# Layer 0's attention probabilities transposed by DMA in 16-bit planes instead of on TensorE

## The chip, the cores and the metric

The kernel runs as one program on one core of a Trainium2 chip. What is measured is the time of one execution on the device, in microseconds (us). Each core has five engines that this case speaks of by short names: PE is TensorE (matrix products; PEld is its weight load), DVE is VectorE, ACT is ScalarE, POOL is GpSimd, and SP issues DMAs. Every engine works through its own instructions in a fixed order and waits on semaphores for the others.

## The reference, cut to what matters

Four transformer layers run one after the other on `x` (32 x 112 x 256, float32), with the context `ctx` (32 x 375 x 256). Layers 0 and 2 have only attention onto the context; layers 1 and 3 have attention of the tokens among themselves and then onto the context. Layer 0, which the change is about, is this, with 16 heads of 64 for the queries and 4 for keys and values:

```python
xn, kvn = rmsnorm(x, gq), rmsnorm(kv, gkv)
q = (xn @ wq.T).reshape(B, S, HKV, R, HD)        # R = 4 query heads on each key head
k = (kvn @ wk.T).reshape(B, T, HKV, HD)
v = (kvn @ wv.T).reshape(B, T, HKV, HD)
scores = einsum('bsgrd,btgd->bgrst', q, k) / sqrt(HD)
probs = softmax(scores, axis=-1)                  # 112 x 375 for each batch entry and head
out = einsum('bgrst,btgd->bsgrd', probs, v)
return x + out.reshape(B, S, H * HD) @ wo.T
```

Layer 2 has 16 key and value heads, and a feed-forward part behind the attention. All is float32 but layer 1's quantised attention.

## The kernel before

Two batch entries make a stream, so each layer has 16 streams. A head of one batch entry is a unit (its scores are 112 x 375), two units are a pair, and four pairs (8 heads) are an octet. So a stream has 4 octets or 16 pairs, and layer 0 has 256 pairs and 512 units.

A pair goes through these steps, each on its engine. PE multiplies queries with keys (`tensor_scores`, L1366). DVE takes the row maximum (L1698). ACT takes the exponential and the row sum into the tile `e` (L1563). DVE inverts the sum (L1705), and POOL multiplies `e` by it (weigh, L1964). The probabilities then lie with the queries on the partitions, while the product with the values needs the keys there. So they are transposed, and the kernel has two ways to do it:

- In layers 0 and 3 PE transposes (a turn, L1380): three blocks of 125 keys for each unit, into one of four PSUM banks (`ring`), from where DVE (L1784) or ACT (L1603) copies them into `probs`.
- In layer 2 (`WORDS = (2,)`) a DMA transposes. It handles 16-bit elements, so DVE (L1730) or POOL (L1946) first splits each float32 word into a low and a high half (`halves`, three buffers), SP issues one transposing DMA for the pair (a flip, L1996) into one of two `planes`, and DVE (L1734) or ACT (L1537) merges the two planes into `probs`. A flip waits until the merge of the pair two before it has emptied its plane.

The product of an octet's probabilities with the values (pv) is L1411 in layer 0 and L1418 in layer 2. All products with weights are L1437; their results leave PSUM by copies on DVE or ACT.

The score tile has four banks, one for each unit. With a layer in `QUADS = (0, 2, 3)` PE computes the scores of two pairs in one go, when the exponentials of the two pairs before have freed all four banks.

The order on each engine is computed before the launch. `Plan` lists all steps with an engine (V for DVE, A for ACT, VA for whichever is free first, G, T, D), a cost and a due position; `arrange` then plays them through, gives each free engine the open step with the earliest position, and so fixes the five orders and who does each VA step. A change of a cost or a position therefore reorders every engine.

Of the kernel before, what the change touches and what calls it, by code (L numbers as in the profile page):

```python
# [15 lines left out]
P = 128  # L16
# [14 lines left out]
WORDS = (2,)  # L31
SPLIT_BY = ("V", "G")
# [8 lines left out]
QUADS = (0, 2, 3)  # L41
# [134 lines left out]
class Plan:  # L176
# [34 lines left out]
    def place_attention(self):  # L211
# [20 lines left out]
        self.ones = [p for p in self.pairs if p.octet.layer == 1]  # L232
        self.nth_of_one = {p: i for i, p in enumerate(self.ones)}
# [9 lines left out]
    def halves_before(self, p):  # L243

        i = self.nth_halved[p]
        found = [self.halved[i - SPLITS]] if i >= SPLITS else []
        if p in [h for h in self.halved if h.octet.layer > 1][:SPLITS]:
            found = found + self.ones[-STEPSLOTS:]
        return found

    def steps_before(self, p):

        i = self.nth_of_one[p]
        if i >= STEPSLOTS:
            return [self.ones[i - STEPSLOTS]]
        return [h for h in self.halved if h.octet.layer == 0][-SPLITS:]
# [51 lines left out]
    def wide(self, layer, s):  # L308
# [6 lines left out]
        self.row(e + 3.5, e + 4.6, [("o", layer, s, 0, m, "V") for m in range(KC)])  # L315
# [98 lines left out]
    def list_steps(self):  # L414
        for p in self.pairs:
# [78 lines left out]
    def before(self, kind, x):  # L494
# [12 lines left out]
        elif kind == "exp":  # L507
            yield "max", x
            if x.index >= ES // 2:
                if self.pairs[x.index - ES // 2].octet.layer == 1:  # L510
                    yield "eight", self.pairs[x.index - ES // 2]
                elif self.in_words(self.pairs[x.index - ES // 2].octet):
                    yield "split", self.pairs[x.index - ES // 2]
                else:
                    for u in self.pairs[x.index - ES // 2].units:
                        yield "job", self.turn_of[u]
        elif kind == "eight":
            yield "weigh", x
            for p in self.steps_before(x):
                yield "flip", p  # L520
        elif kind == "split":
            yield "weigh", x
            for p in self.halves_before(x):
                yield "flip", p
# [4 lines left out]
        elif kind == "flip" and self.in_words(x.octet):  # L529
            yield "split", x  # L530
# [371 lines left out]
def four_layers(nc, x_in, ctx_in, w_in, v_in, c_in, causal_in, out):  # L902
    plan = Plan()
    with ExitStack() as stack:
# [3 lines left out]
        def sem(name):  # L908
# [24 lines left out]
        halves = sb("halves", [P, SPLITS, 4 * CHUNKS * P], U16)  # L933
        steps = halves[:, :, :].rearrange("p a n -> p (a n)")[:, 0:STEPSLOTS * 8 * P].bitcast(BF16).rearrange(
            "p (a n) -> p a n", a=STEPSLOTS)
# [63 lines left out]
        halved = {"V": sem("halved_v"), "G": sem("halved_g")}  # L999
# [114 lines left out]
        def steps_of(p):  # L1114

            runs = 4 if is_own(p.octet) else CHUNKS
            return steps[0:S, plan.nth_of_one[p] % STEPSLOTS, 0:2 * runs * P]

        def halves_of(p):

            return halves[0:S, plan.nth_halved[p] % SPLITS, :]
# [10 lines left out]
        def split(eng, wait, p):  # L1132
# [5 lines left out]
            return [(to[:, h, :, 0:T], src[:, h, :, :]) for h in range(2)]  # L1138
# [358 lines left out]
        def scalar_program(act):  # L1497
# [6 lines left out]
            for kind, x_ in plan.order["A"]:  # L1504
# [38 lines left out]
        def scalar_exp(wait, p):  # L1543
            o = p.octet
            wait.wait_ge(maxed, nth["max", p])
            if p.index >= ES // 2:
# [3 lines left out]
                elif plan.in_words(before.octet):  # L1550
                    wait.wait_ge(halved[plan.split_by[before]], nth["split", before])
# [135 lines left out]
        def vector_program(dve):  # L1687
            wait = Waits(dve)
            vector_setup(dve, wait)
            for kind, x_ in plan.order["V"]:  # L1690
# [37 lines left out]
                elif kind == "split":  # L1728
                    for to, src in split(dve, wait, x_):
                        ins = dve.tensor_copy(to, src)  # L1730
                    ins.then_inc(halved["V"], 1)
# [3 lines left out]
                elif kind == "eight":  # L1735
                    p = x_
                    wait.wait_ge(weighed, nth["weigh", p])
                    for before in plan.steps_before(p):
# [160 lines left out]
        def pool_program(pool):  # L1899
# [5 lines left out]
            nc.gpsimd.memset(halves[:, :, :], 0).then_inc(consts_made, 1)  # L1905
# [63 lines left out]
        def sync_program(sp):  # L1969
# [6 lines left out]
            for kind, x_ in plan.order["D"]:  # L1976
# [140 lines left out]
```

## Time and profile before

| | |
|---|---|
| time, median of 3 runs | 4849.32 us (4847.84 to 4849.81) |
| the profiled execution | 4847.86 us, its span 4846.1 us |
| PE busy over the span | 4440.9 us, 92% |
| DVE, ACT, POOL busy | 2955.7, 2974.7, 2282.1 us |

The span is the stretch from the first to the last instruction of the profiled execution. Layer 0 fills about the first 930 us, layer 1 the stretch to about 2100 us, layer 2 that to about 3680 us, and layer 3 the rest; neighbours overlap by some tens of us. Busy shares differ much between them, so the stretches are read one by one.

### The profile page before, as it was taken

What the parts mean: (1) busy time and instruction counts of PE and PEld (TensorE: products, weight loads), DVE (VectorE), ACT (ScalarE), POOL (GpSimd) and SP (SyncE); (2) the same over time, 40 slices, a digit from 0 to 9 for tenths busy, and PEclk for the clock granted to TensorE, in tenths of its full rate; (3) what the DMA queues carried; (4) which work ended last, traced back from release to release, by engine and by line L of the source; (5) the groups of instructions that cost most, each with busy time, mean ns of one, the idle gap of its engine ahead of it and who ended that gap; (6) DMA issues with size and microseconds to landing.
All of it is one profiled execution on the core that took longest, in us unless ns stands there. A gap on an engine that the chain in (4) does not pass through costs nothing.

```text
span 4846.1 us, 84907 instructions
## 1 busy us (share of the span) xinstructions
PE 4440.9 (92%) x30496; PEld 3230.0 (67%) x30496; DVE 2955.7 (61%) x6426; ACT 2974.7 (61%) x9009; POOL 2282.1 (47%) x4132
## 2 busy tenths in 40 slices
PE   8999999967787878789999999999999999999998
PEld 5666666646565656566666666666667777778777
DVE  6566566566666666666555555555555666667665
ACT  4555555688888888885444454444445666666664
POOL 3333333465656565664444444444444444444443
PEclk9999999979888888889999999999999999999999
DMA  2000000032333232343433333333332100000000
GB/s 85 21 21 24 21 21 22 25 90 62 62 61 64 61 62 63 61 86 68 98 76 77 75 74 77 77 74 74 77 76 47 41 19 19 18 19 19 18 18 7
DMA packets 631891, 249.53 MB, mean 51 GB/s; under 512 B 596784, under 2 KB 613424, under 8 KB 630064
## 3 DMA queue, kind: packets, MB, share of 16 engines
q1 hardware_dynamic: 631472, 244.10, 23.0%
q8 instruction: 244, 4.00, 0.3%
q14 instruction: 175, 1.43, 0.1%
HBM read 82.53 MB, written 14.68 MB: 20 GB/s over the span
## 4 chain that ended last, share of the span: by engine, by line
PE 82%; ACT 8%; POOL 4%; DVE 3%; issue 2%; DMA 2%; SPq 0%; ACTq 0%; POOLq 0%; DVEq 0%
PE ring L1437 51%; PE score L1366 11%; PE ring L1380 7%; ACT e L1563 5%; PE ring L1418 3%; PE ring L1411 3%; PE ring L1426 2%; DMA probs<-halves 2%; POOL e L1961 1%; POOL e L1964 1%; PE ring L1377 1%; PE ring L1401 1%; ACT work L1624 1%; PE ring L1452 1%; DVE nmax L1698 1%
## 5 line engine op out<-in xcount | busy, mean ns | idle before, releaser
L1964 POOL TENSOR_SCALAR e<-e,rsum 112x375 f32<-112x375 f32 (+1 forms) x2048 | 1102.2, 556 | 1677.4 <-DVE rsum L1705 1642.5
L1698 DVE TENSOR_REDUCE nmax<-score 112x2 f32<-112x750 f32 (+1 forms) x1152 | 1066.4, 951 | 407.0 <-PE score L1366 406.4
L1563 ACT ACTIVATE e<-score,nmax 112x375 f32<-112x375 f32 (+1 forms) x2048 | 1038.6, 537 | 117.8 <-DVE nmax L1698 115.5
L1437 PE MATMUL ring<-h,weights 128*128 128x224 f32 x3840 | 872.1, 369 | 34.5 <-ACT work L1624 24.9
L1437 PEld LDWEIGHTS ring<-h,weights 128*128 128x128 f32 x3840 | 734.3, 197 | 145.1 <-issue 52.7
L1366 PE MATMUL score<-keys,q 64*112 64x375 f32 (+2 forms) x3584 | 607.3, 493 | 235.4 <-ACT e L1563 231.4
L1603 ACT COPY probs<-ring 125x336 f32<-125x336 f32 (+1 forms) x625 | 252.5, 452 | 746.2 <-PE ring L1380 635.4
L1366 PEld LDWEIGHTS score<-keys,q 64*112 64x112 f32 (+2 forms) x3584 | 232.7, 166 | 539.0 <-ACT e L1563 289.5
L1437 PE MATMUL ring<-weights,ctx 128*128 128x512 f32 (+4 forms) x1536 | 587.1, 515 | 0.0
L1437 PE MATMUL ring<-ctx,weights 128*128 128x375 f32 x1536 | 567.2, 491 | 1.0 <-DVE heads L1799 0.8
L1563 ACT ACTIVATE e<-score,nmaxc,quant 112x375 f32<-112x375 f32 (+1 forms) x1024 | 555.1, 554 | 10.7
L1961 POOL TENSOR_SCALAR e<-e,rsumw 112x375 f32<-112x375 f32 (+1 forms) x1024 | 497.2, 505 | 30.3
L1380 PEld LDWEIGHTS ring<-consts,e 112*125 112x125 f32 x3072 | 372.4, 188 | 129.3 <-issue 90.4
L1563 ACT ACTIVATION_READ_ACCUMULATOR e<-score,nmax 112x1 f32 x2048 | 458.1, 224 | 0.0
L1380 PE MATMUL ring<-consts,e 112*125 112x112 f32 x3072 | 415.3, 279 | 5.1 <-POOL e L1964 3.0
L1437 PEld LDWEIGHTS ring<-weights,ctx 128*128 128x128 f32 (+2 forms) x1536 | 306.9, 202 | 143.8 <-issue 96.2
L1437 PE MATMUL ring<-work,weights 128*128 128x224 f32 (+1 forms) x1792 | 398.4, 372 | 1.0 <-DVE work L1827 0.6
L1437 PEld LDWEIGHTS ring<-ctx,weights 128*128 128x128 f32 x1536 | 277.6, 191 | 174.6 <-issue 66.8
L1437 PEld LDWEIGHTS ring<-work,weights 128*128 128x128 f32 x1792 | 335.1, 190 | 38.6 <-issue 12.3
L1850 DVE COPY values<-ring 125x128 f32<-125x128 f32 (+4 forms) x368 | 162.3, 470 | 272.9 <-PE ring L1437 272.0
L1437 PE MATMUL ring<-heads,weights 128*128 128x224 f32 x1536 | 323.0, 359 | 3.6 <-ACT work L1624 1.8
L1437 PEld LDWEIGHTS ring<-heads,weights 128*128 128x128 f32 x1536 | 286.1, 192 | 21.3 <-issue 10.2
(128 smaller groups left out, 5782.1 us busy)
## 6 DMA issues: line engine op xcount, KB each, us to landing
ctx<-ctx_t SPq DMA_DIRECT2D x128, 375.0 KB, 3.1
out_t<-x SPq DMA_DIRECT2D x64, 224.0 KB, 2.0
x<-out_t SPq DMA_DIRECT2D x48, 224.0 KB, 2.6
weights<-weights SPq DMA_DIRECT2D x7, 1024.0 KB, 5.9
probs<-halves SPq DMA_TRANSPOSE x320, 2.7
planes<-halves SPq DMA_TRANSPOSE x256, 3.4
x<-x_t SPq DMA_DIRECT2D x16, 224.0 KB, 2.5
weights<-weights SPq DMA_DIRECT2D x1, 3328.0 KB, 11.5
```

What stands on the lines that cost most here:

```text
L1366: ins = pe.matmul(score_bank(u)[0:S, n * width:(n + 1) * width], lhs, rhs, start=not masked, stop=not masked or n == nt - 1)
L1380: ins = pe.transpose(dst[0:R, c * S:(c + 1) * S], src[:, c * R:(c + 1) * R], idt[0:S, 0:S])
L1411: ins = pe.matmul(ps[64 * odd:64 * odd + 64, 0:4 * S], vs[chunk_rows(0, c), c, kv:kv + 64], four_heads(o, c, odd), start=c == 0, stop=c == ...
L1418: ins = pe.matmul(ps[64 * odd:64 * odd + 64, i * S:(i + 1) * S], vs[chunk_rows(2, c), c, hd:hd + 64], probs_of(o, c, 2 * i + odd if plan.i ...
L1426: ins = pe.matmul(ps[32 * p:32 * p + 32, 0:S], vs[chunk_rows(layer, c), c, hd:hd + 32], probs_of(o, c, p + 4 * odd, S), start=c == 0 and o ...
L1437: ins = pe.matmul(out_, a, b_, start=n == 0, stop=n == len(parts) - 1)
L1563: ins = nc.scalar.activation(e_of(u)[:, n * width:(n + 1) * width], score_bank(u)[0:S, n * width:(n + 1) * width], ACT.Exp, bias=minus, sc ...
L1603: ins = nc.scalar.copy(dst, src)
L1698: ins = dve.tensor_reduce(to, src, AX, ALU.max, negate=True)
L1850: ins = dve.tensor_copy(dst, src)
L1961: ins = nc.gpsimd.tensor_scalar(mine, mine, rsumw[0:S, slot(u), n:n + 1], ROUND, ALU.mult, ALU.add)
L1964: ins = nc.gpsimd.tensor_scalar(mine, mine, rsum[0:S, slot(u), n:n + 1], 0.0, ALU.mult, ALU.add)
```

## The change

Layer 0 joins layer 2 in `WORDS`, so its turns and their copies go, and a split, a flip and a merge for each of its 256 pairs come. A split is now two steps, one for each half, which may be on two engines: in layer 0 POOL does the low half and ACT the high half (`"GA"`), in layer 2 DVE both halves of one pair and POOL both of the next, as before. Every merge, in layer 2 too, is now on DVE. Layer 0 leaves `QUADS`: its scores go pair by pair. The keys of layer 0 are cut into 128, 128 and 119 instead of three times 125, and pv and the output product of layer 0 have later positions.

```diff
-WORDS = (2,)
-SPLIT_BY = ("V", "G")
+WORDS = (0, 2)
+SPLIT_BY = {0: ("GA",), 2: ("VV", "GG")}
+MERGE_BY = "V"
...
-QUADS = (0, 2, 3)
+QUADS = (2, 3)
...
     def halves_before(self, p):
...
+        a, z = self.place_of(p)
+        i = self.nth_turned[p]
+        return [o for o in self.turned[max(0, i - 6):i] if self.place_of(o)[0] < z and a < self.place_of(o)[1]]
...
-        self.row(e + 3.5, e + 4.6, [("o", layer, s, 0, m, "V") for m in range(KC)])
+        late = 1.0 if layer == 0 else 0
+        self.row(e + 3.5 + late, e + 4.6 + late, [("o", layer, s, 0, m, "V") for m in range(KC)])
...
-                by = SPLIT_BY[self.nth_halved[p] % len(SPLIT_BY)]
-                self.add("split", p, by, 1.7, p.index + 1.4)
-                self.add("flip", p, "D", 4.2, p.index + 1.6)
-                self.add("merge", p, "VA", 1.45, p.index + 2.4)
+                by = SPLIT_BY[o_.layer]
+                for h in range(2):
+                    e = by[self.nth_halved[p] % len(by)][h]
+                    self.add("split", (p, h), e, {"G": 0.95, "A": 0.8, "V": 0.6}[e], p.index + 1.4)
+                self.add("flip", p, "D", 3.5, p.index + 1.6)
+                self.add("merge", p, MERGE_BY, 0.9 if MERGE_BY == "V" else 1.2, p.index + 2.4)
...
+                elif kind == "split":
+                    to, src = split(wait, *x_)
+                    nc.scalar.copy(to, src).then_inc(halved["A"], 1)
...
-                    wait.wait_ge(halved[plan.split_by[before]], nth["split", before])
+                    split_done(wait, before)
...
-                    for to, src in split(pool, wait, x_):
-                        ins = nc.gpsimd.tensor_scalar(to, src, 1.0, 0.0, ALU.mult, ALU.add)
-                    ins.then_inc(halved["G"], 1)
+                    to, src = split(wait, *x_)
+                    nc.gpsimd.tensor_scalar(to, src, 1.0, 0.0, ALU.mult, ALU.add).then_inc(halved["G"], 1)
...
-                        wait.wait_ge(halved[plan.split_by[p]], nth["split", p])
+                        split_done(wait, p)
```

The rest of the diff is bookkeeping: one buffer `halves` is laid out by places for layers 0, 1 and 2, and waits go by overlap of those places.

PE's order before, in the middle of layer 0, from one output product (`ring<-heads,weights`) on (`score<-keys,q` are scores, `ring<-consts,e` turns, `ring<-probs,values` pv):

```order
L1437 MATMUL ring<-heads,weights 128x224 x16
L1366 MATMUL score<-keys,q 112x375 x4
L1380 MATMUL ring<-consts,e 125x112 x12
L1437 MATMUL ring<-h,weights 128x224 x4
L1437 MATMUL ring<-work,weights 128x375 x2
L1411 MATMUL ring<-probs,values 64x448 x6
L1366 MATMUL score<-keys,q 112x375 x4
L1380 MATMUL ring<-consts,e 125x112 x12
```

Twelve transposes, the turns of four units, follow every block of scores here, and they are what the change takes out.

PE's order now, from such an output product on:

```order
L1446 MATMUL ring<-heads,weights 128x224 x16
L1375 MATMUL score<-keys,q 112x375 x2
L1420 MATMUL ring<-probs,values 64x448 x6
L1375 MATMUL score<-keys,q 112x375 x2
L1446 MATMUL ring<-work,weights 128x375 x2
L1375 MATMUL score<-keys,q 112x375 x2
L1446 MATMUL ring<-h,weights 128x224 x2
L1375 MATMUL score<-keys,q 112x375 x2
L1446 MATMUL ring<-h,weights 128x224 x2
L1446 MATMUL ring<-work,weights 128x375 x2
```

The turns are gone from layer 0. Its scores stand in 237 rows instead of 128: 225 rows of one pair, 8 of two, 3 of three and one of six.

DVE's order before, in layer 0 (`nmax<-score` is the maximum, `probs<-ring` the copy of a turn, `heads<-ring` that of a pv, `q<-ring` that of a query product):

```order
L1698 TENSOR_REDUCE nmax<-score 112x2 x2
L1784 COPY probs<-ring 125x3x112 x2
L1705 RECIPROCAL rsum<-sums 112x2
L1824 TENSOR_SCALAR q<-ring 128x224 x2
L1705 RECIPROCAL rsum<-sums 112x2
L1799 COPY heads<-ring 128x4x112
```

The copies of turns behind the maxima are what goes here.

DVE's order now, in layer 0 (`probs<-planes` is a merge):

```order
L1710 TENSOR_REDUCE nmax<-score 112x2
L1745 COPY probs<-planes 128x1344
L1717 RECIPROCAL rsum<-sums 112x2
L1728 SCALAR_TENSOR_TENSOR h<-x,vectors,rdev 128x224 x2
L1810 COPY heads<-ring 128x4x112
L1710 TENSOR_REDUCE nmax<-score 112x2
L1745 COPY probs<-planes 128x1344
```

A merge now stands between the maxima, about one for each pair. DVE has 512 merges in all, where it had 130 (ACT had the other 126 of layer 2); its copies of turns in cross attention fall from 464 to 236, and its query copies from 205 to 143.

## Rows read from the trace of the kernel before

**Rows 1.** Section 1 of the page: engine, busy us, share, instructions.
```profile
PE 4440.9 (92%) x30496; PEld 3230.0 (67%) x30496; DVE 2955.7 (61%) x6426; ACT 2974.7 (61%) x9009; POOL 2282.1 (47%) x4132
```

**Rows 2.** Busy time by stretch: inside layers 0, 2, 1 and 3.
```profile
core 0: us, PE busy (x) PEld busy (x) DVE busy (x) ACT busy (x) POOL busy (x), PEclk, DMA share, GB/s
97.40:866.00 768.60, 763.64 (x4239) 518.10 (x4238) 460.15 (x947) 411.08 (x1249) 286.03 (x462) 1.00 0.08 23
2400.00:3400.00 1000.00, 1000.00 (x5571) 666.47 (x5571) 555.04 (x1061) 476.26 (x1127) 422.43 (x573) 1.00 0.37 76
1200.00:2000.00 800.00, 603.57 (x4004) 468.64 (x4003) 489.38 (x1121) 672.39 (x2001) 483.90 (x1001) 0.85 0.32 62
3800.00:4800.00 1000.00, 954.33 (x9601) 775.42 (x9594) 693.09 (x1664) 629.58 (x2329) 462.30 (x971) 0.98 0.06 17
```

**Rows 3.** The chain of waits, 0 to 1000 us: the first and last output products.
```profile
97.44 6.07 PE ring L1437 x32
...
847.53 6.07 PE ring L1437 x32
```

**Rows 4.** Timeline, layer 0: start us, us, engine, line, operation, out<-in, count.
```profile
507.33 1.52 PE L1366 MATMUL score<-keys,q 64*112 64x375 f32 x8
508.79 1.56 PE L1380 MATMUL ring<-consts,e 112*125 112x112 f32 x12
510.18 1.69 PE L1437 MATMUL ring<-h,weights 128*128 128x224 f32 x8
...
521.12 0.92 PE L1437 MATMUL ring<-h,weights 128*128 128x224 f32 x4
521.97 1.52 PE L1366 MATMUL score<-keys,q 64*112 64x375 f32 x8
...
524.81 0.94 PE L1437 MATMUL ring<-h,weights 128*128 128x224 f32 x4
525.58 1.89 PE L1437 MATMUL ring<-weights,work 128*125 128x256 f32 x8
```

**Rows 5.** Timeline of PE, cut at 508.0 us: later records of the scores of 507.33.
```profile
507.74 1.11 PE L1366 MATMUL score<-keys,q 64*112 64x375 f32 x6
```

**Rows 6.** Groups, layer 0, 100 to 900 us: count, busy us, mean ns, idle before.
```profile
L1964 POOL TENSOR_SCALAR e<-e,rsum 112x375 f32<-112x375 f32 x444 | 258.7, 599 | 470.7 <-DVE rsum L1705 468.5
L1603 ACT COPY probs<-ring 125x336 f32<-125x336 f32 x249 | 96.1, 443 | 329.8 <-PE ring L1380 328.2
L1784 DVE COPY probs<-ring 125x336 f32<-125x336 f32 x195 | 90.1, 497 | 0.0
L1520 ACT ACTIVATE work<-ctx 128x750 f32<-128x750 f32 x26 | 21.1, 812 | 0.0
```

**Rows 7.** Groups, layer 2, 2400 to 3400 us.
```profile
L1964 POOL TENSOR_SCALAR e<-e,rsum 112x375 f32<-112x375 f32 x352 | 227.5, 658 | 445.9 <-DVE rsum L1705 445.9
L1946 POOL TENSOR_SCALAR halves<-e 112x750 uint16<-112x750 uint16 x177 | 150.4, 867 | 7.7
L1537 ACT COPY probs<-planes 128x1344 uint16<-128x1344 uint16 x89 | 130.2, 1462 | 124.6 <-DMA planes<-halves 124.6
L1734 DVE COPY probs<-planes 128x1344 uint16<-128x1344 uint16 x89 | 75.8, 852 | 7.8 <-DMA planes<-halves 7.8
```

**Rows 8.** The tile planes, 2400 to 3400 us: durations in ns, and landing.
```profile
L1996 SPq DMA_TRANSPOSE planes<-halves x177: 1260/1361/2196, 2400.4 to 3394.3; - x177
...
DMA to landing us min/median/max: 3.4/3.4/4.4
```

**Rows 9.** Waits of SP's queue, 2400 to 3400 us: us in total, times, longest.
```profile
SPq L1241 <- DVE probs L1734: 57.1, 26, 2.8
SPq L1241 <- ACT probs L1537: 53.1, 34, 2.5
```

**Rows 10.** PE in 10 us pieces behind layer 0 and in layer 3.
```profile
990.00:1000.00 10.00, 3.10 (x12) 0.62 0.89 214
3780.00:3790.00 10.00, 7.67 (x44) 0.90 0.00 0
```

More of the change, by code:

```diff
@@ L231, in place_attention @@
         self.nth_halved = {p: i for i, p in enumerate(self.halved)}
-        self.ones = [p for p in self.pairs if p.octet.layer == 1]
-        self.nth_of_one = {p: i for i, p in enumerate(self.ones)}
+        self.turned = [p for p in self.pairs if p.octet.layer == 1 or self.in_words(p.octet)]
+        self.nth_turned = {p: i for i, p in enumerate(self.turned)}
+        self.nth_of_one = {p: i for i, p in enumerate(p for p in self.pairs if p.octet.layer == 1)}
         for p in self.pairs:
@@ L243, in halves_before, with place_of @@
     def halves_before(self, p):
[L245 to L256, printed above, removed]
+        a, z = self.place_of(p)
+        i = self.nth_turned[p]
+        return [o for o in self.turned[max(0, i - 6):i] if self.place_of(o)[0] < z and a < self.place_of(o)[1]]
+    def place_of(self, p):
+        if p.octet.layer == 1:
+            at = self.nth_of_one[p] % STEPSLOTS * 8 * P
+            return at, at + 8 * P
+        at = self.nth_halved[p] % SPLITS * 4 * CHUNKS * P
+        return at, at + 4 * CHUNKS * P
     def in_words(self, o):
@@ L512, in before @@
                 elif self.in_words(self.pairs[x.index - ES // 2].octet):
-                    yield "split", self.pairs[x.index - ES // 2]
+                    for h in range(2):
+                        yield "split", (self.pairs[x.index - ES // 2], h)
                 else:
@@ L518, in before @@
             yield "weigh", x
-            for p in self.steps_before(x):
+            for p in self.halves_before(x):
                 yield "flip", p
         elif kind == "split":
-            yield "weigh", x
-            for p in self.halves_before(x):
+            yield "weigh", x[0]
+            for p in self.halves_before(x[0]):
                 yield "flip", p
@@ L529, in before @@
         elif kind == "flip" and self.in_words(x.octet):
-            yield "split", x
+            for h in range(2):
+                yield "split", (x, h)
             i = self.nth_halved[x]
@@ L1116, in steps_of @@
             runs = 4 if is_own(p.octet) else CHUNKS
-            return steps[0:S, plan.nth_of_one[p] % STEPSLOTS, 0:2 * runs * P]
+            at = plan.place_of(p)[0]
+            return halves[0:S, at:at + 2 * runs * P].bitcast(BF16)
         def halves_of(p):
-            return halves[0:S, plan.nth_halved[p] % SPLITS, :]
+            a, z = plan.place_of(p)
+            return halves[0:S, a:z]
         def planes_of(p):
@@ L1137, in split, with split_done @@
             src = e[0:S, pair_slots(p), 0:T].bitcast(U16).rearrange("p a (n h) -> p h a n", h=2)
-            return [(to[:, h, :, 0:T], src[:, h, :, :]) for h in range(2)]
+            return to[:, h, :, 0:T], src[:, h, :, :]
+        def split_done(wait, p):
+            for h in range(2):
+                wait.wait_ge(halved[plan.split_by[p, h]], nth["split", (p, h)])
         def merge(wait, p):
@@ L1728, in vector_program @@
                 elif kind == "split":
[L1729 to L1731 removed]
+                    to, src = split(wait, *x_)
+                    dve.tensor_copy(to, src).then_inc(halved["V"], 1)
                 elif kind == "merge":
@@ L1737, in vector_program @@
                     wait.wait_ge(weighed, nth["weigh", p])
-                    for before in plan.steps_before(p):
+                    for before in plan.halves_before(p):
                         flip_done(wait, before)
```

13 lines of the change are left out of this document (6 added, 7 removed).

## The prediction

> **What bounds the kernel now.** I read the busy shares of the page first: PE is busy 92% of the span, the others 47% to 61% [rows 1]. A mean over four layers says little, so the busy times by stretch come next [rows 2]. In layer 0 PE is busy 763.64 of 768.60 us, 99.4%, at a granted clock of 1.00, which is its 2.4 GHz level; DVE is at 60%, ACT at 53%, POOL at 37%. Layer 2 is bound by PE too (1000 of 1000 us). Layer 1 is not: ACT is busy 84% there, PE 75%. Layer 3 is in between, PE at 95.4%. So what PE is spared in layer 0 is gained, as long as the others keep up. The chain of waits gives the period: the output products of two streams that lie 13 streams apart start at 97.44 and 847.53 us, so a stream takes 57.7 us and a pair 3.6 us [rows 3].
>
> **What goes from PE.** The timeline shows the turns of four units between 508.79 and 510.18 us, where the next product starts: 1.39 us [rows 4]. Layer 0 has 512 units, so 128 such groups: 128 x 1.39 = 178 us. PE is the engine that is never free there, so all of it lies on the path. The change's order holds no turn in layer 0, so that the change fails to remove them is no case to weigh.
>
> **What comes to PE.** Scores of two pairs in one go take 508.79 - 507.33 = 1.46 us [rows 4], for four passes of two records each (a float32 product shows as two records, and two units run side by side). The first pass takes 507.74 - 507.33 = 0.41 us [rows 5], so the other three take 1.05 us. How long a pair alone takes no row shows: at least 0.73 us, half of the block, and at most two passes of the dearest kind, 0.82 us. I take 0.82, since each block then has a first and a last pass. By it a further pair in the same block costs 1.46 - 0.82 = 0.64 us. The order has 225 blocks of one pair, 8 of two, 3 of three and one of six: 184.5 + 11.7 + 6.3 + 4.0 = 206.5 us, where 128 blocks of two took 186.9. That is 20 us more (none, by the lower end). Ahead of a score block a query product's four records take 521.97 - 521.12 = 0.85 us, ahead of another product 525.58 - 524.81 = 0.77 us [rows 4]; 109 blocks more make 109 x 0.08 = 9 us. Cutting the keys at 128 leaves the columns of pv, and so its time, as they are. PE's work in layer 0 thus falls by 178 - 29 = 149 us, or from 57.7 to 48.4 us for each stream, 3.0 us for a pair.
>
> **What comes to the others.** By stream (768.60 / 57.7 = 13.3 streams in the stretch; 13.9 in the 800 us of the groups):
> - DVE was busy 460.15 / 13.3 = 34.5 us [rows 2]. It loses 14 copies of turns of 0.46 us (90.1 us over 195), 6.5 us [rows 6], and gets 16 merges of 0.852 us, 13.6 us [rows 7]: 41.6 us, 86% of 48.4.
> - ACT was busy 30.9 us. It loses 18 copies of 0.39 us (96.1 over 249), 6.9 us [rows 6], and gets 16 splits. No row shows ACT splitting. Its Square over 750 elements took 0.812 us [rows 6], its merge of 1344 16-bit elements 1.462 us, which is 0.816 us for 750 [rows 7]; the two agree, and 16 x 0.81 = 13.0 us. That makes 37.0 us, 76%. Some query copies move from DVE to ACT, which evens the two out a little.
> - POOL was busy 21.5 us and gets 16 splits of 0.867 us, 13.9 us [rows 7]. Its weigh took 258.7 / 444 = 0.58 us in layer 0 and 227.5 / 352 = 0.65 us beside the 16-bit copies of layer 2 [rows 6, 7], so 32 of them add 2 us: 37.4 us, 77%.
> - SP issues 16 flips of 1.36 us in a stream, 22 us [rows 8], ahead of the next loads of ctx and x in its queue. In layer 2 the same queue holds the same steps, and PE waits for nothing; I count nothing. The DMA engines are busy 37% in layer 2 at 177 flips in 1000 us [rows 2, 8]; at one for 3.0 to 3.3 us it will be about 65%.
>
> None of these is over PE's 48.4 us, so PE stays the busiest, but no longer by far, and this is the term that decides: how much PE waits. The stretches give its ends [rows 2]. With DVE at 60% and ACT at 53% PE idles 0.6%; at 55% and 48%, 0%; at 69% and 63% (layer 3), 4.6%; with ACT at 84% (layer 1), 24.6%, at a mean clock of 0.85. The new layer 0 has DVE at about 80% and PE still busiest, so it is nearer to layer 3 than to layer 1, where PE has less to do than ACT; I take 7%. Then a stream takes 48.4 / 0.93 = 52.0 us, and 16 x 3.6 = 58 us of the gain are given back.
>
> **Layer 2.** Its 126 merges of 1.46 us on ACT become as many of 0.85 us on DVE, 107 us over about 1500 us: DVE goes from 55.5% to about 63%, more where it takes other copies as well. PE is at 100% there and covers it, so I count nothing. If that cover goes, the price is layer 3's share of idle time, 4.6% of 1500 us, 69 us. Layers 1 and 3 keep their steps; their order is computed anew, which I take to be neutral.
>
> **The sum.** -178 + 20 + 9 + 58 = -91 us on the profiled execution's 4847.86 us: 4757 us. The median of the runs is 1.5 us above that execution, so 4758 us.
>
> **Rivals.**
> - PE hardly waits (0 to 3.5%): 4847.86 - 149 is 4700 us on the median's scale, and 3.5% make a stream 50.2 us, 4728 us. For it: all loads are under PE's, and layer 2 runs the same steps with no idle time, though at half the rate. Against it: no stretch of this kernel has four engines over 75% busy.
> - DVE and the flips hold PE up by 11% to 15%: a stream takes 54.4 to 57.0 us, 4795 to 4838 us. Layer 2 losing half of its 69 us on top of the forecast would give 4793 us, the same region. For it: DVE's fixed order now has a merge between almost any two maxima, so a merge that waits for its flip holds the next maximum, the exponential behind it, and in the end PE's scores.
> - Slower: the loop through the two planes becomes the clock of layer 0. A flip takes 3.4 us from issue to landing [rows 8], its merge 0.85 us, and the flip two pairs on may start only then. So two pairs need at least 4.25 us and the time for which a landed plane lies before DVE gets to it. The old pace is 7.2 us for two pairs, so from 2.95 us of lying on, the kernel is slower. At 3.5 us a pair takes 3.9 us and a stream 62 us: 16 x 4.3 = 69 us more, 4918 us. For it: in layer 2, at a pair for 5.6 us, 60 of 177 flips already waited for a merge, the longest 2.8 us [rows 9]. PE's clock would then fall as well: in ten us with PE busy 3.10 it was granted 0.62, with 7.67 0.90 [rows 10]. Against it: the merge on DVE is 0.6 us shorter than the one on ACT that half of these waited for, and the waits come from the bunching of pairs.
> - No change: PE's wait is 16%, just what was saved.
>
> The Trainium skill has a rule that speaks for the slower rival: the page "VectorE: DVE Perf Modes", section "Rules for kernel authors", advises TensorE for a 128 x 128 transpose where PSUM will do as its target, and the crossbar of the DMA only otherwise. By that rule layer 0 as it was is the better one and the time is the slower rival's, 4918 us. The trace bears it out for one pair's latency (1.39 us for four units on PE against 3.4 us for two by DMA), but not for layer 2, where PE loses no time.
>
> **How the numbers follow.** Chances: hardly any wait 0.26; the forecast (3.5% to 11%, 4728 to 4795 us) 0.42; held up by 11% to 15% 0.14; no change 0.06; slower 0.12. A measurement of this kernel can tell about 0.2%, 10 us, from no change. The first three are faster by more than that: 0.82. The range goes from 4695 us, just under no waits at all, to 4838 us, where the third case ends and the last two are left out. The far ends of the unknown costs are a score block that costs nothing extra (29 us less) and PE idle as in layer 1 (16 x 6.5 us more than before, 4953 us); I leave both outside.
>
> **What would show it.** Right: no turns in layer 0, the period of its output products near 52 us, PE there at 91% to 97% with a clock of at least 0.95, DVE near 80%, merges of 0.85 us, splits on ACT near 0.81 us, layer 2 with PE at 100% as before. Wrong: a pair of scores alone well off 0.82 us; SP waiting for merges in most flips and landed planes lying 3 us; PE in layer 2 with idle time; a granted clock below 0.9 in layer 0.

## The result, and the profile after

The changed kernel takes 4808.13 us (median of 4 runs, 4803.75 to 4812.69), the kernel before beside it 4849.57 us: a ratio of 0.9914 [0.9902, 0.9926], a gain of 41 us where 91 were forecast. The profiled execution is the slowest of the four, 4812.69 us, with a span of 4810.9 us.

Where the gain lies is read from the stores of `x`, one at the end of each stream and layer. Against before, in the two profiled executions, the first store of layer 0 comes 4.2 us late; from there to the fifteenth 53.6 us are gained; from there to the end of layer 1 9.1 us are lost again, in layer 2 1.5 us are gained, in layer 3 6.5 us lost (a second kernel with the same order, below, loses 1.1 us there, so this belongs to the one execution). So 14 streams of layer 0 hold all of the gain, and the edges of the layer give a part of it back. The stores lie 57.98 us apart before and 54.15 us after (758.1 / 14).

Section 1 of the page of after, for [rows 1]: engine, busy us, share, instructions.

```profile
PE 4351.9 (90%) x28960; PEld 3061.3 (64%) x28960; DVE 3218.1 (67%) x6578; ACT 2875.4 (60%) x8857; POOL 2645.9 (55%) x4388
```

PE lost 89 us of work; POOL and DVE got 364 and 262. By stretch, for [rows 2]: after, between the first and the fifteenth store of layer 0, and in layer 2.

```profile
core 0: us, PE busy (x) PEld busy (x) DVE busy (x) ACT busy (x) POOL busy (x), PEclk, DMA share, GB/s
108.20:866.30 758.10, 709.69 (x3125) 390.42 (x3126) 580.32 (x978) 529.67 (x1347) 606.27 (x719) 0.98 0.64 125
2400.00:3400.00 1000.00, 1000.00 (x5607) 667.30 (x5606) 668.15 (x1198) 331.12 (x1000) 443.22 (x575) 1.00 0.38 76
```

The same 14 streams of before:

```profile
104.00:915.70 811.70, 806.33 (x4484) 546.65 (x4481) 486.17 (x1004) 437.77 (x1330) 305.24 (x495) 1.00 0.07 22
```

A fourteenth of each is one stream. PE falls from 57.6 to 50.7 us of 54.15, 94% busy at a granted clock of 0.98; DVE has 41.5 us, ACT 37.8, POOL 43.3. Layer 2 keeps PE at 100%.

PE's timeline in the middle of layer 0 of after, for [rows 4]: start us, us, engine, line, operation, count.

```profile
539.31 0.89 PE L1375 MATMUL score<-keys,q 64*112 64x375 f32 x4
540.13 1.02 PE L1446 MATMUL ring<-h,weights 128*128 128x224 f32 x4
541.08 0.89 PE L1375 MATMUL score<-keys,q 64*112 64x375 f32 x4
541.90 1.53 PE L1446 MATMUL ring<-work,weights 128*128 128x375 f32 x4
543.27 0.92 PE L1446 MATMUL ring<-h,weights 128*128 128x224 f32 x4
544.12 0.89 PE L1375 MATMUL score<-keys,q 64*112 64x375 f32 x4
```

From start to start a pair of scores alone takes 540.13 - 539.31 = 0.82 us. A query product between two score blocks takes 541.08 - 540.13 = 0.95 us, one with a score block on one side 544.12 - 543.27 = 0.85 us, and before, with none, it took 0.77 us [rows 4]. So each side of a score block costs its neighbour some 0.09 us.

The groups of layer 0 after, 100 to 800 us, for [rows 6, 7]: count, busy us, mean ns, idle before and its releaser.

```profile
L1974 POOL TENSOR_SCALAR e<-e,rsum 112x375 f32<-112x375 f32 x417 | 304.9, 743 | 120.4 <-DVE rsum L1717 120.0
L1957 POOL TENSOR_SCALAR halves<-e 112x750 uint16<-112x750 uint16 x208 | 221.8, 1069 | 13.8
L1745 DVE COPY probs<-planes 128x1344 uint16<-128x1344 uint16 x208 | 206.1, 992 | 70.4 <-DMA planes<-halves 70.0
...
L1546 ACT COPY halves<-e 112x750 uint16<-112x750 uint16 x208 | 169.9, 818 | 110.9 <-POOL e L1974 108.7
```

ACT's split takes the 0.81 us of the forecast. POOL's weigh, 599 ns before, has a mean of 743, and its split 1069 where layer 2 had 867. The same instructions by tile and line: durations in ns as minimum/median/maximum.

```profile
L1974 POOL TENSOR_SCALAR e<-e,rsum x417: 582/592/2751, 99.6 to 799.9; 112x375 f32<-112x375 f32 x139
...
L1957 POOL TENSOR_SCALAR halves<-e x208: 820/831/2288, 100.3 to 798.1; 112x750 uint16<-112x750 uint16 x104
...
L1745 DVE COPY probs<-planes x208: 834/861/2954, 100.5 to 797.9; 128x1344 uint16<-128x1344 uint16 x104
...
DMA to landing us min/median/max: 3.4/3.5/5.4
```

The medians are those of undisturbed instructions; the means are made by some that take two to four times as long. The excess is 417 x (743 - 592) ns = 63 us on the weighs and 208 x (1069 - 831) ns = 50 us on the splits, 8.7 us a stream. Laid beside what DVE was doing, 101 us of it stand in instructions that overlap a merge, and the other 12 us in instructions that overlap an operation of two SBUF inputs; beside maxima alone there is none. One of them, on POOL and then on DVE:

```profile
716.73 3.32 POOL L1974 TENSOR_SCALAR e<-e,rsum 112x375 f32<-112x375 f32 x2
```

```profile
717.97 1.62 DVE L1745 COPY probs<-planes 128x1344 uint16<-128x1344 uint16 x2
```

The second weigh starts at 717.30 us, DVE runs two merges from 717.97 us on, and the weigh ends 2.75 us after its start: 0.59 us of its own, the 1.62 us of the merges, and 0.54 us more that nothing in the trace accounts for. The Trainium skill says on the page "GPSIMD Engine Reference", section "1. Specifications", that GpSimd's SBUF interfaces are shared with VectorE, with contention beside some of VectorE's instructions (a two-port mode, or two SBUF inputs). The trace agrees: the stretched ones lie beside the 16-bit merges and the operations of two SBUF inputs, not beside maxima. That a merge runs in such a two-port mode no run here shows.

What waits for what, 100 to 800 us of after: us in total, times, longest us.

```profile
POOL e L1974 <- DVE rsum L1717: 120.0, 86, 7.0
ACT halves L1546 <- POOL e L1974: 108.7, 106, 3.3
...
PEld score L1375 <- ACT e L1575: 57.1, 61, 2.8
...
PE score L1375 <- ACT e L1575: 21.7, 24, 2.2
```

ACT's splits wait for POOL with the next exponentials behind them, and scores need a bank which an exponential has not yet freed. PE itself stands idle 21.7 us for that; the 57.1 us of PEld are waits of its weight loads, in part beside a product that still runs (PE's idle time between the first and the fifteenth store is 48 us in all), so the two may not be added up as idle time of PE. SP's queue, same stretch, for [rows 9]:

```profile
SPq L1250 <- ACT halves L1546: 188.1, 120, 5.9
SPq L2006 <- POOL halves L1957: 71.1, 82, 3.2
SPq L1250 <- DVE probs L1745: 71.1, 53, 5.3
```

Of 209 flips 53 wait for a merge; more wait for a split.

### The profile page after: what moved, and what is told of

It reads as the page before. It is cut to its first block, busy times and chain, and to the rows that moved or that the text cites. A ratio compares the mean times of both kernels' runs of the same rounds, so it can differ in the third digit from the quotient of the medians.

```text
span 4810.9 us, 83209 instructions
## 1 busy us (share of the span) xinstructions
PE 4351.9 (90%) x28960; PEld 3061.3 (64%) x28960; DVE 3218.1 (67%) x6578; ACT 2875.4 (60%) x8857; POOL 2645.9 (55%) x4388
## 4 chain that ended last, share of the span: by engine, by line
PE 66%; POOL 14%; ACT 7%; issue 6%; DMA 4%; DVE 4%; SPq 0%; POOLq 0%; ACTq 0%; DVEq 0%
PE ring L1446 46%; PE score L1375 7%; POOL e L1974 7%; ACT e L1575 4%; PE ring L1389 4%; POOL halves L1957 4%; PE ring L1427 3%; DMA probs<-halves 2%; PE ring L1435 2%; DMA planes<-halves 1%; POOL e L1971 1%; PE ring L1386 1%; PE ring L1410 1%; DVE nmax L1710 1%; DVE probs L1745 1%
## 5 line engine op out<-in xcount | busy, mean ns | idle before, releaser
L1974 POOL TENSOR_SCALAR e<-e,rsum 112x375 f32<-112x375 f32 (+1 forms) x2048 | 1197.5, 601 | 1273.0 <-DVE rsum L1717 1239.8
L1446 PE MATMUL ring<-h,weights 128*128 128x224 f32 x3840 | 896.4, 374 | 42.1 <-ACT work L1636 24.0
L1375 PE MATMUL score<-keys,q 64*112 64x375 f32 (+2 forms) x3584 | 642.9, 502 | 234.0 <-ACT e L1575 229.1
L1745 DVE COPY probs<-planes 128x1344 uint16<-128x1344 uint16 x512 | 480.9, 940 | 151.4 <-DMA planes<-halves 146.2
L1957 POOL TENSOR_SCALAR halves<-e 112x750 uint16<-112x750 uint16 x512 | 494.5, 975 | 28.4 <-DMA planes<-halves 0.9
L1446 PE MATMUL ring<-work,weights 128*128 128x224 f32 (+1 forms) x1792 | 409.2, 378 | 11.6 <-DVE work L1737 11.0
L1615 ACT COPY probs<-ring 125x336 f32<-125x336 f32 (+1 forms) x340 | 141.7, 458 | 376.1 <-PE ring L1389 269.0
L1861 DVE COPY values<-ring 125x128 f32<-125x128 f32 (+3 forms) x406 | 188.0, 489 | 253.5 <-PE ring L1446 253.0
```

The source lines that it names most:

```text
L1375: ins = pe.matmul(score_bank(u)[0:S, n * width:(n + 1) * width], lhs, rhs, start=not masked, stop=not masked or n == nt - 1)
L1446: ins = pe.matmul(out_, a, b_, start=n == 0, stop=n == len(parts) - 1)
L1615: ins = nc.scalar.copy(dst, src)
L1745: dve.tensor_copy(to, src).then_inc(merged["V"], 1)
L1861: ins = dve.tensor_copy(dst, src)
L1974: ins = nc.gpsimd.tensor_scalar(mine, mine, rsum[0:S, slot(u), n:n + 1], 0.0, ALU.mult, ALU.add)
```

## The experiments

The theories: A, POOL's work, stretched beside DVE's merges, sets when PE gets its next scores. B, the loop of flip and merge through two planes does. C, PE's own work fell less than forecast, since score blocks of one pair are dearer. D, formed on the way: a queue order, ACT's split waiting for POOL with exponentials behind it. In the table the period is the distance of stores in layer 0, first to fifteenth, in the profiled execution. The time of before lies between 4848.25 and 4851.63 us in all groups.

| kernel | median us | ratio to before | period us |
|---|---|---|---|
| changed kernel | 4808.13 | 0.9914 [0.9902, 0.9926] | 54.15 |
| words2 | 4849.10 | 0.9996 [0.9987, 1.0005] | 58.11 |
| planes3 | 4806.85 | 0.9910 [0.9895, 0.9924] | 54.32 |
| pairs_only | 4917.25 | 1.0139 [1.0121, 1.0157] | 62.43 |
| quads0 | 4887.02 | 1.0071 [1.0054, 1.0088] | 59.20 |
| pool_lite | 4773.51 | 0.9841 [0.9826, 0.9856] | 52.34 |
| merge_lite | 4752.67 | 0.9799 [0.9784, 0.9813] | 51.04 |
| both_lite | 4746.77 | 0.9785 [0.9770, 0.9800] | 50.80 |
| mix | 4808.77 | 0.9914 [0.9898, 0.9931] | 53.96 |
| costs | 4817.67 | 0.9931 [0.9917, 0.9946] | 54.85 |
| merge_va | 4822.33 | 0.9948 [0.9930, 0.9966] | 55.34 |
| o_apart | 4796.21 | 0.9892 [0.9877, 0.9908] | 53.92 |
| nudge_c | 4793.17 | 0.9883 [0.9866, 0.9899] | 53.15 |
| late_split | 4782.62 | 0.9863 [0.9848, 0.9879] | 52.59 |
| nudge_b | 4792.24 | 0.9876 [0.9862, 0.9891] | 52.99 |
| later_split | 4794.92 | 0.9882 [0.9865, 0.9898] | 53.24 |
| late_merge | 4792.68 | 0.9882 [0.9866, 0.9899] | 53.59 |
| late_apart | 4821.39 | 0.9936 [0.9921, 0.9951] | 52.07 |
| late_pool | 4750.34 | 0.9792 [0.9777, 0.9807] | 50.45 |

### Layer 2's part, and the planes

words2: layer 0 as before, layer 2 as changed.

```diff
-WORDS = (0, 2)
+WORDS = (2,)
-QUADS = (2, 3)
+QUADS = (0, 2, 3)
```

> The changed kernel with layer 0 put back to transposes on TensorE and to scores of two pairs in one go; what stays is the change in layer 2 (all merges on VectorE) and the later output product of layer 0. If layer 2 is covered by TensorE, as I held, the time is that of before, 4850 us within 10; if the merges on VectorE cost layer 2 something, it is up to 70 us slower.

4849.10 us: layer 2's merges on DVE cost nothing, as forecast.

planes3: a third plane, same order of instructions; the space comes from smaller constants.

```diff
-PLANES = 2
+PLANES = 3
...
-            if i >= PLANES:
-                yield "merge", self.halved[i - PLANES]
+            if i >= 2:
+                yield "merge", self.halved[i - 2]
...
```

> The changed kernel with its order as it is, but with three planes instead of two, so that a flip waits for the merge three pairs before it (space from smaller constants; layer 3 reads its mask and identity from other places). Theory B: the queue's waits for merges (71 us in 700) go and the time falls by 15 to 50 us, to 4760 to 4793 us. Theory A and C: within 8 us of 4808 us.

4806.85 us. SP's waits for merges between 100 and 800 us fall from 71.1 to 3.9 us, and those for ACT's splits rise from 188 to 251 us instead. A flip that need not wait for the merge two pairs before changes nothing in the time; B falls.

### The two halves of layer 0's change, each alone

quads0: turns by DMA, but scores of two pairs in one go as before.

```diff
-QUADS = (2, 3)
+QUADS = (0, 2, 3)
```

> The changed kernel with layer 0 put back among the layers whose scores are computed for two pairs in one go (its order is computed anew). Theory C: 109 fewer score blocks save 0.26 us each, 28 us, and the time is 4775 to 4785 us. Theory A: pairs come to GpSimd in twos, its idle time between grows, and the time is 4810 to 4850 us.

4887.02 us, slower than before. Its stretch of 150 to 750 us, and its waits of 100 to 800 us:

```profile
150.00:750.00 600.00, 507.63 (x2235) 297.75 (x2234) 435.28 (x696) 380.25 (x961) 426.79 (x513) 0.94 0.58 113
```

```profile
PEld score L1375 <- ACT e L1575: 71.2, 33, 3.7
PE score L1375 <- ACT e L1575: 56.1, 29, 3.1
```

PE is busy 85% at a granted clock of 0.94. Ahead of its scores it stands idle 56 us for exponentials, where it was 22 us in the changed kernel, and each wait is about twice as long: two pairs' banks must all be free. The kernel is 79 us above the changed one, beyond what orders of the same work differ by below. Scores pair by pair are what makes the change gain, whatever they cost PE.

pairs_only: scores pair by pair, turns on PE as before.

```diff
-WORDS = (0, 2)
+WORDS = (2,)
```

> Layer 0 turns its probabilities on TensorE as before the change (four turns a stream and pair with VectorE's copy), but its scores go pair by pair as after it; layer 2 stays as in the changed kernel. 99 more score blocks than the kernel before has in layer 0 (227 for 128), beside a TensorE that is 93% busy there. If a block more costs what the forecast gave it (0.18 us of scores and 0.08 us of switching, 0.26 in all): 4849.6 + 26, so 4870 to 4882, ratio 1.004 to 1.007. If the switches cost about 0.2 us as the traces of the changed kernel read: 0.4 us each, 4849.6 + 40, so 4884 to 4895, ratio 1.007 to 1.0095. If blocks cost nothing beside the waits that pair by pair takes away: 4840 to 4855. The first fits theory A (GpSimd and VectorE set the pace), the second theory C (TensorE's own work grew more than forecast).

4917.25 us, 69 us above before, for 99 blocks more: 0.70 us each, above both expectations. Between its first and fifteenth store:

```profile
113.50:987.50 874.00, 851.46 (x4478) 538.31 (x4476) 484.28 (x966) 454.44 (x1361) 302.25 (x494) 0.99 0.07 21
```

PE's work is 851.46 / 14 = 60.8 us a stream where it was 57.6: 3.2 us for 99 / 16 = 6.2 blocks, 0.52 us each; the rest are waits. Of the 0.52 us some 0.1 us is the granted clock, 0.99 here and 1.00 before (an estimate: 1% of 60.8 us over 6.2 blocks). This speaks for C. With pairs_only as the base, taking the turns off PE is worth 4917 - 4808 = 109 us, near the 120 us (178 less 58 of waits) that the forecast's terms make of it.

### Shorter work on POOL and DVE, same order

pool_lite computes only 25 of 375 columns of POOL's half of layer 0's split. merge_lite merges only 96 of the 672 words of a pair's planes from the ninth pair on (192 of 1344 16-bit elements; the 1344 columns of its expectation are these elements). both_lite does both. What they leave out is that.

```diff
 to, src = split(wait, *x_)                 # pool_lite, on POOL
+if x_[0].octet.layer == 0:
+    to, src = to[:, :, 0:25], src[:, :, 0:25]
...
 to, src = merge(wait, x_)                  # merge_lite, on DVE
+if x_.octet.layer == 0 and plan.nth_halved[x_] >= 8:
+    to, src = to[:, 0:96, :], src[:, 0:96, :]
```

> The changed kernel with its order as it is, but in layer 0 GpSimd splits only 25 of 375 columns of each low half (the rest of the planes is left out, so the probabilities of layer 0 are not the reference's). Theory A, GpSimd sets the pace of layer 0 (a weigh of 1.46 us and a split of 1.07 us a pair, 44 us busy of 54 us a stream, both stretched beside VectorE's merges): a pair costs GpSimd about 0.8 us less, a stream falls from 54 to 49 to 51 us, and the kernel from 4808 to 4735 to 4765 us. Theory B, the loop of flip and merge through two planes sets it: 4800 to 4810 us. Theory C, TensorE's own work grew (scores alone, dearer switches): 4800 to 4810 us.

> The changed kernel with its order as it is, but from the ninth pair of layer 0 on VectorE merges only 96 of 1344 columns (so layer 0's probabilities are not the reference's). Theory A: without long merges beside them GpSimd's weigh goes back from 0.73 to 0.58 us and its split from 1.07 to 0.83 us, GpSimd is busy 35 us a stream, and a stream falls to 49 to 51 us (4735 to 4765 us). Theory B: the loop is 0.9 us shorter for two pairs, and the time falls too, but with GpSimd's durations as they were. Theory C: 4800 to 4810 us.

> Both cuts at once: in layer 0 GpSimd splits 25 of 375 columns, and VectorE merges 96 of 1344 from the ninth pair on; the order as in the changed kernel, layer 0's probabilities not the reference's. Theory A (the shared work of GpSimd and VectorE makes TensorE wait): nearly all waits go, a stream comes to 49.5 to 50.5 us, TensorE's own work with dearer switches, and the kernel to 4725 to 4745 us. If something else holds TensorE up as well (ScalarE's splits that wait for GpSimd with exponentials behind them, the flips), it stays at the 4753 us of the cut merges alone.

34.6, 55.5 and 61.4 us less than the changed kernel. Weigh and stretch of pool_lite, of merge_lite, and of both_lite, 150 to 750 us:

```profile
L1976 POOL TENSOR_SCALAR e<-e,rsum 112x375 f32<-112x375 f32 x368 | 268.8, 744 | 200.2 <-DVE rsum L1717 198.8 <-DMA planes<-halves 0.3
...
150.00:750.00 600.00, 576.34 (x2555) 317.92 (x2555) 451.11 (x793) 432.45 (x1103) 376.57 (x585) 0.98 0.68 130
```

```profile
L1976 POOL TENSOR_SCALAR e<-e,rsum 112x375 f32<-112x375 f32 x379 | 238.2, 642 | 140.7 <-DVE rsum L1717 140.4
...
150.00:750.00 600.00, 589.01 (x2637) 324.75 (x2635) 379.23 (x820) 444.02 (x1136) 437.26 (x603) 0.99 0.70 134
```

```profile
L1978 POOL TENSOR_SCALAR e<-e,rsum 112x375 f32<-112x375 f32 x380 | 242.6, 651 | 245.1 <-DVE rsum L1717 243.9
```

```profile
150.00:750.00 600.00, 590.38 (x2642) 326.05 (x2641) 365.23 (x822) 443.62 (x1137) 326.78 (x604) 0.99 0.70 134
```

Short merges bring the weigh from 743 to 642 ns without a change to POOL; short splits leave it at 744. So DVE's merges slow POOL, as A has it, and POOL's length by itself is worth the smaller part. The larger part is not the stretch of POOL alone: merge_lite leaves POOL busier than pool_lite does (437 and 377 of 600 us) and is faster, and it takes time from DVE as well (DVE is busy 379 us against 451). What the stretch is worth and what DVE's own length is worth no run separates. Both together leave PE 98.4% busy, and the period is 50.8 us, not the 48.4 us of PE's work in the forecast: no relief of the others gets below 50, which is C's share.

### Other engines for the same work

mix gives DVE every third low half; costs writes the measured durations into the plan (that of a split on POOL for layer 2 too); merge_va lets ACT take merges where it has room (67 of 203 between 100 and 800 us). Each is planned anew.

```diff
-SPLIT_BY = {0: ("GA",), 2: ("VV", "GG")}
+SPLIT_BY = {0: ("GA", "GA", "VA"), 2: ("VV", "GG")}      # mix
...
-            self.add("weigh", p, "G", (2.7 if own else 1.15) + (0.3 if q else 0), p.index + 1.0)
+            self.add("weigh", p, "G", (2.7 if own else 1.45 if o_.layer == 0 else 1.15) + (0.3 if q else 0), p.index + 1.0)      # costs
...
-{"G": 0.95, "A": 0.8, "V": 0.6}
+{"G": 1.07, "A": 0.8, "V": 0.6}      # costs
...
-                self.add("merge", p, MERGE_BY, 0.9 if MERGE_BY == "V" else 1.2, p.index + 2.4)
+                self.add("merge", p, MERGE_BY, 1.0 if o_.layer == 0 else 0.9, p.index + 2.4)      # costs
...
-                self.add("merge", p, MERGE_BY, 0.9 if MERGE_BY == "V" else 1.2, p.index + 2.4)
+                self.add("merge", p, "VA" if o_.layer == 0 else "V", 1.2 if o_.layer == 0 else 0.9, p.index + 2.4)      # merge_va
```

> The changed kernel, but in layer 0 VectorE does the low half of every third pair instead of GpSimd (order computed anew). Theory A with GpSimd as the pace: GpSimd has 5.7 us a stream less, VectorE 3.2 us more, and the time falls by 10 to 30 us, to 4778 to 4798 us. If VectorE's load is what counts, it rises by 10 to 25 us.

> The changed kernel with the planner's costs for layer 0 set to what its trace shows: a weigh 1.45 us instead of 1.15, a split on GpSimd 1.07 instead of 0.95, a merge 1.0 instead of 0.9; the engines do the same steps in an order computed anew. If the order's wrong costs are what makes TensorE wait, the time falls by 10 to 30 us (4778 to 4798); if the load itself is, it stays within 8 us of 4808 us.

> The changed kernel with layer 0's merges free to go to ScalarE too, where its plan has room (a merge there is costed at 1.2 us). If VectorE's merges slow GpSimd by standing beside it (theory A as the runs with fewer columns left it): each merge moved gives GpSimd's weighing and split time back, 4780 to 4800. If it is ScalarE's exponentials that TensorE waits for: ScalarE, 70% busy, becomes later, 4810 to 4840. If neither bounds (theory C): 4803 to 4813.

0.6, 9.5 and 14 us above the changed kernel. Moving work between engines that are all 70% to 80% busy gained nothing here. That costs and merge_va lose is not shown: orders of the same work differ by as much (nudge_c, below).

### The order on the engines

late_split plans ACT's split 0.6 of a pair later, so that the next exponentials stand ahead of it; nudge_b 0.35, later_split 1.2; late_merge is late_split with DVE's merges 0.6 later too. o_apart puts a stream's two output products about two pairs apart, late_apart is o_apart and late_split. nudge_c computes the plan with 0.82 for ACT's split, with no theory behind it. late_pool is late_split with the short split on POOL, which leaves out what pool_lite does.

```diff
-self.add("split", (p, h), e, {"G": 0.95, "A": 0.8, "V": 0.6}[e], p.index + 1.4)
+self.add("split", (p, h), e, {"G": 0.95, "A": 0.8, "V": 0.6}[e], p.index + (2.0 if e == "A" else 1.4))       # late_split
...
-self.row(e + 3.5 + late, e + 4.6 + late, [("o", layer, s, 0, m, "V") for m in range(KC)])
+self.row(e + 3.5 + late, e + 4.6 + 2.0 * late, [("o", layer, s, 0, m, "V") for m in range(KC)])  # o_apart
...
-{"G": 0.95, "A": 0.8, "V": 0.6}
+{"G": 0.95, "A": 0.82, "V": 0.6}                                                     # nudge_c
```

> The changed kernel with ScalarE's split of a pair planned 0.6 of a pair later, so that the next pair's exponentials stand ahead of it; only where an instruction stands changes. The trace of the changed kernel has ScalarE's split waiting 109 us for GpSimd's weighing between 100 and 800 us, with exponentials behind it that TensorE's scores wait for (79 us). If that queueing is what TensorE pays: up to half of those waits go, 4770 to 4795. If GpSimd and VectorE set the pace by their own length (theory A): the wait only changes its place, 4800 to 4820. If TensorE's own work sets it (theory C): 4800 to 4815.

> ScalarE's split planned 0.35 of a pair later (0.6 gave 4782.6, 1.2 gave 4794.9, none 4808.1). If the delay itself pays (theory D): between the two, 4782 to 4800. If the times are scatter of the orders: as likely above 4800 as below.

> ScalarE's split planned 1.2 of a pair later than in the changed kernel (instead of 0.6). If exponentials still wait behind splits at 0.6 (theory D goes on): 4765 to 4778. If at 0.6 the gain is had and a later split only makes flip, merge and the products that use them later: 4783 to 4800.

> ScalarE's split planned 0.6 of a pair later and VectorE's merge too (3.0 instead of 2.4), in layer 0. In the trace with the later split alone VectorE's merges wait 88 us for flips between 100 and 800 us, with maxima and inversions behind them. If that is the same queueing on another engine (theory D): 4765 to 4778. If the wait has no one behind it that TensorE needs: 4778 to 4788. If the later merge holds up the next flip, which wants the plane free: 4788 to 4805.

> The changed kernel with the two output products of a stream in layer 0 (6.15 us each on TensorE, back to back now) planned about two pairs apart, so that VectorE, ScalarE and GpSimd get no 12 us in which no new scores come, followed by pairs in a bunch. If the bunching makes the waits of layer 0: 4775 to 4798. If the work of GpSimd and VectorE sets the pace whatever its order (theory A): 4800 to 4815. If TensorE's own work does (theory C): 4803 to 4815.

> The kernel with ScalarE's split planned 0.6 of a pair later and the two output products of a stream in layer 0 about two pairs apart. Alone they gave -26 and -12 us against the changed kernel. If queueing on ScalarE comes from the bunches of pairs that follow the output products, both are one cost: 4778 to 4787. If they are two: 4764 to 4775.

> The changed kernel, its plan computed with 0.82 us for ScalarE's split instead of 0.80: no theory has a gain in this, it only draws another order of layer 0. If an order's own scatter is small beside the 26 us of the later split: 4803 to 4815. If the scatter is as large: outside that, anywhere in 4780 to 4830.

> The kernel with ScalarE's split planned 0.6 of a pair later, and GpSimd's split in layer 0 over 25 of 375 columns (the other columns of the low halves are left out). With the whole split the later plan gave 4782.6, and the short split alone 4773.5. If the queueing on ScalarE (theory D) and GpSimd's length (theory A) are the same microseconds, since ScalarE only waits for GpSimd because that is late: 4765 to 4778. If they are two costs that add up: 4773.5 - 26, so 4740 to 4755.

late_split, at 4782.62 us and with all work done, beats both kernels. Its 14 streams, and its waits of 100 to 800 us:

```profile
111.60:847.90 736.30, 698.10 (x3113) 386.25 (x3110) 582.02 (x980) 526.17 (x1332) 605.95 (x716) 0.99 0.67 128
```

```profile
ACT halves L1546 <- POOL e L1974: 127.6, 112, 3.2
...
PEld score L1375 <- ACT e L1575: 40.1, 59, 1.5
...
PE score L1375 <- ACT e L1575: 7.8, 14, 1.2
```

PE's idle time fell from 3.5 to 2.7 us a stream and its work from 50.7 to 49.9, with the granted clock at 0.99 instead of 0.98. ACT's splits wait longer than in the changed kernel (127.6 us for 108.7), but PE stands idle for exponentials 7.8 us ahead of its scores instead of 21.7, as D has it. Against D: nudge_c, with no reason, gains 15 us (14.0 us of such idle time), and o_apart has the least, 6.9 us, without a later split. The five orders with a later split have periods of 52.1 to 53.6 us, the six planned without one 53.2 to 55.3: they lean D's way and overlap. Whether a later split gains, or an order drawn luckily, stays open. late_apart shows how wide the draw is: its layer 0 has the shortest period with all work done, 52.07 us, and its newly drawn layer 1 is 42 us longer than late_split's.

late_pool and late_split have one order; the short split is worth 32.3 us there and 34.6 us in the changed kernel's order. What POOL's length costs is thus not what the order costs.

## Why the prediction was right in direction and half wrong in size

The mechanism held: the turns left, PE stayed the busiest engine of layer 0, and its saving less some waits, and less what the edges of the layer give back, is the gain. The size is short by 50 us. By the 14 full streams and the edges: forecast 16 x (9.3 - 3.6) = 91 us, nine of work and under four of waits; measured 14 x 3.83 = 53.6 us less 13.3 us at the edges. Of the signs that were named, PE's share (94%), the clock, the splits on ACT and layer 2 came as said; the period (54.15 us for 52) and the merges (0.99 us for 0.85) did not.

- **PE's work, 48.4 us forecast, 49.9 (late_split) to 50.7 us measured.** This term was mis-sized: it has the price of a switch between scores and other products too low. The 0.82 us for a pair alone was right (0.18 us a block). But only the product ahead of a score block was counted, 0.08 us, while the one behind pays as much: another 109 x 0.09 = 10 us. And the 1.39 us of the turns were taken as gone whole. Before, the turns stood behind the scores and paid that price themselves. In pairs_only turns stand behind scores and behind other products, and PE's timeline there shows the difference:

```profile
501.80 0.89 PE L1375 MATMUL score<-keys,q 64*112 64x375 f32 x4
502.61 0.91 PE L1389 MATMUL ring<-consts,e 112*125 112x112 f32 x6
503.36 0.94 PE L1446 MATMUL ring<-h,weights 128*128 128x224 f32 x4
...
505.04 1.99 PE L1446 MATMUL ring<-weights,work 128*125 128x256 f32 x8
506.87 0.81 PE L1389 MATMUL ring<-consts,e 112*125 112x112 f32 x6
507.51 0.94 PE L1446 MATMUL ring<-h,weights 128*128 128x224 f32 x4
```

  Six turns take 503.36 - 502.61 = 0.75 us behind scores and 507.51 - 506.87 = 0.64 us behind another product. So twelve are 1.28 us without the switch, and 128 x 0.11 = 14 us stay with whatever comes behind the scores. With both, and a block more at 0.18 and twice 0.09 us, a stream is 57.6 - 8 x 1.28 + 6.8 x 0.36 = 49.8 us; late_split shows 49.9. In after, at a clock of 0.98, another 0.8 us a stream come on top. So 14 x (9.3 - 6.9) = 34 us are short here, 14 x (9.3 - 7.7) = 22 us of them at late_split's 49.9 us.
- **Waits, 3.6 us a stream forecast, 3.5 us of idle time measured.** The size agrees, 6.4% for 7%, 2 us better in 14 streams; as the next point shows, the loads it was weighed from did not all come, so part of that is luck. Before had 0.4 us of idle time a stream as well (57.98 - 57.6), which I had counted as work: another 5 us better. So the 14 streams are short by 34 - 2 - 5, some 26 us: 14 x (5.7 - 3.83).
- **Why PE waits** was weighed by busy shares alone. DVE came as forecast (41.5 us for 41.6) and ACT too (37.8 for 37.0). POOL did not: 43.3 us for 37.4. Its weigh was taken at layer 2's 0.65 us, but there half of the merges were on ACT, and DVE did 89 in 1000 us [rows 7], where it now does 208 in 700 us. The stretch is 8.7 us a stream (weighs and splits), not 2. What the stretch alone is worth is not shown: the 55 to 61 us of merge_lite and both_lite hold DVE's shorter merges as well.
- **The edges, 25 us.** The forecast let all 16 streams gain 5.7 us. Two streams at the ends of the layer don't: instead of 11 us gained, 4.2 us are lost in filling and 9.1 us in draining (4.8 + 4.5 for the last stream and layer 1 in planes3's trace, 0.6 us gained in both_lite's). Shorter merges and splits take the draining loss away, but DVE's and POOL's load of splits and merges is not the only way to it: pairs_only, which has neither in layer 0, loses 9.5 us in filling and 7.1 us from its fifteenth store to the end of layer 1. The cause of the edges stays open.
- **Layer 2, nothing**: right (words2). Merges there have a mean of 874 ns after:

```profile
L1745 DVE COPY probs<-planes 128x1344 uint16<-128x1344 uint16 x178 | 155.6, 874 | 40.7 <-DMA planes<-halves 40.7
```

- **The rivals.** The time falls into the second one's region, 4795 to 4838 us, but not by its sum: PE idles 6.4%, not 11% to 15%, and a stream takes 54.15 us, under its 54.4 to 57.0 us; the edges and PE's dearer work bring the time there. Its mechanism, merges of DVE in the way, is a part of the truth: they hold up POOL beside them. Its other part, a merge that waits for its flip, was touched by late_merge alone: planned later, DVE's merges wait 70 us for flips instead of late_split's 88 us, and the kernel is 10 us slower, which is inside the scatter of orders. The slower rival's loop through two planes is out (planes3). By the Trainium skill's advice to transpose on TensorE, in "VectorE: DVE Perf Modes", section "Rules for kernel authors", the change would have been slower. The runs agree with it as long as scores go two pairs at a time (quads0, 1.0071) and differ once they go pair by pair (0.9914).

## What to carry to other kernels

When a block of work is cut into more blocks on the bound engine, price each cut with both of its neighbours: here 0.36 us, where one side of the timeline gave 0.27 us. The work that is taken out has neighbours too: 0.11 of the 1.39 us of a block of turns were such a price, and stayed. A gain per period counts only for the periods between filling and draining; here the two ends gave 13 us back. Where GpSimd and VectorE work side by side, compare means with medians: a mean taken from a stretch with half as many neighbours is too low.

## What the runs showed of the hardware

A GpSimd instruction that meets a 16-bit copy of VectorE takes up to 2.75 us for 0.59, and a merge up to 2.95 us for 0.86; both lose, the median instruction loses nothing. A block of scores (64 x 112 weights) costs PE about 0.1 us in the product on each side of it, be that a query product (0.77, 0.85 and 0.95 us with none, one and two such neighbours) or six turns (0.64 and 0.75 us). Orders of one and the same work, computed from a cost of 0.80 or 0.82 us, differ by 15 us (4808 and 4793 us), so a gain of that size is to be told from an unchanged order.
